# Order of the shared experts of chunk 2, its routing, and the first gathered block in a two-layer mixture-of-experts kernel

## What was changed

The shared experts of chunk 2 move behind the sorted tiles, so that the 2T shared tiles of chunks 2 and 3 follow each other there. The router of chunk 2 stays ahead of the sorted tiles, together with the normalisation of chunk 3, and the ranking and addressing of chunk 2 go into steps 1 to 3 of the first half's tiles, those of chunk 3 into steps 4 and 5, one or two steps later than before. The 8 gathered blocks of the first half are added in steps 18 to 25 rather than 15 to 22, and the adding of the second half's blocks is spread over the 2T shared tiles.

```diff
--- before.py
+++ after.py
@@ -177,8 +177,10 @@
...
     T = TILES[layer]
     SPLITS = T + E
+    FIRST = B // 2
     with ExitStack() as ctx:
         def sb(n, shape, dt):
             return ctx.enter_context(nc.sbuf_tensor(f"{name}_{n}", shape, dt))
@@ -251,17 +253,21 @@
         psy = sh.pair_a
         ps_results = sh.pair_a[:, 0]
 
-        def router_bank(c):
-            return sh.pair_a[:, 1] if c == B - 1 else sh.misc
+        def logits_bank(c):
+            return sh.bank if c == B - 1 else sh.misc
+
+        def route_bank(c):
+
+            return sh.misc[:, 0:P] if c < FIRST else sh.pair_a[:, 1, P * (c - FIRST):P * (c - FIRST + 1)]
 
         def psr(c):
-            return router_bank(c)[:, 0:TT * RC].rearrange("p (q c) -> p q c", c=RC)
+            return route_bank(c)[:, 0:TT * RC].rearrange("p (q c) -> p q c", c=RC)
 
         def ps_place(c):
-            return router_bank(c)[:, 64:64 + TT * E].rearrange("p (q e) -> p q e", e=E)
+            return route_bank(c)[:, 64:64 + TT * E].rearrange("p (q e) -> p q e", e=E)
 
         def ps_count(c):
-            return router_bank(c)[:, 96:96 + E]
+            return route_bank(c)[:, 96:96 + E]
 
         def before(c):
 
@@ -379,8 +385,7 @@
                 if last:
                     for c in range(B):
                         sp.wait_ge(combined, TT * (c + 1))
-                        if c == B - 1:
-                            sp.wait_ge(added, B)
+                        sp.wait_ge(added, c + 1)
                         sp.dma_start(out[:, TT * c:TT * (c + 1)], sh.x[:, TT * c:TT * (c + 1)]).then_inc(stored, 16)
                     sp.wait_ge(stored, 16 * B)
 
@@ -419,17 +424,21 @@
                     ln.made(pe, c)
                     if c == 0:
                         pe.wait_ge(router_split, 2)
-                    elif c == B - 1:
-                        pe.wait_ge(added, c)
-                    else:
+                    elif c <= FIRST:
                         pe.wait_ge(idx_made, c)
+                    if c == FIRST:
+                        pe.wait_ge(tab_made, 1)
                     for kt in range(KT):
-                        ins = split3(pe, router_bank(c)[0:RC], rw_hi[:, kt], rw_lo[:, kt], x_hi[c % 2][:, kt],
+                        ins = split3(pe, logits_bank(c)[0:RC], rw_hi[:, kt], rw_lo[:, kt], x_hi[c % 2][:, kt],
                                      x_lo[c % 2][:, kt], start=(kt == 0), stop=(kt == KT - 1))
                     ins.then_inc(logits_made, 1)
 
                 def turn_logits(c):
                     pe.wait_ge(logits_held, c + 1)
+                    if c == FIRST:
+                        pe.wait_ge(added, FIRST)
+                    elif c == B - 1:
+                        pe.wait_ge(neg_exp_made, c)
                     for q in range(TT):
                         ins = pe.transpose(psr(c)[:, q], logits[:, q * P:(q + 1) * P], sh.ident[0:RC, 0:RC])
                     ins.then_inc(logits_turned, 1)
@@ -478,7 +487,7 @@
                     pe.wait_ge(hid_lo_made, k + 1)
                     if t == 0 and c > 0:
                         pe.wait_ge(added, c)
-                    if t == 0 and c == B - 1:
+                    if t == 0 and c == FIRST:
                         pe.wait_ge(y_kept, 2 * PAIRS)
                     for q in range(TT):
                         rows = slice(q * P, (q + 1) * P)
@@ -539,7 +548,7 @@
                 if first:
                     for kt in range(KT):
                         ln.turn(pe, sh.bank, 0, kt)
-                for c in range(B - 1):
+                for c in range(FIRST):
                     router(c)
                     for t in range(T):
                         k = c * T + t
@@ -555,11 +564,14 @@
                             down(k - 1)
                         if t == 1:
                             ln.turn(pe, sh.bank, c + 1, 0)
-                down((B - 1) * T - 1)
-
-                pe.wait_ge(tab_made, 1)
+                down(FIRST * T - 1)
+                router(FIRST)
+                ln.turn(pe, sh.bank, B - 1, 0)
+
                 owners = []
+                pe.wait_ge(logits_held, FIRST + 1)
                 turn_rows(0)
+                ln.turn(pe, sh.bank, B - 1, 1)
                 for i in range(2 * PAIRS):
                     h, m = i // PAIRS, 2 * (i % PAIRS)
                     if i == PAIRS:
@@ -569,29 +581,32 @@
                     if i + 1 < 2 * PAIRS:
                         turn_rows(i + 1)
                     if i == 0:
+                        turn_logits(FIRST)
                         pe.wait_ge(w_split, SPLITS)
                     expand(i, owners[i])
+                    if i == 1:
+                        pe.wait_ge(logits_held, B)
                     if i >= 1:
                         turn_hidden(i - 1)
                     if i >= 2:
                         contract(i - 2, owners[i - 2])
                     if i == 0:
                         router(B - 1)
-                    if i == 1:
+                    if i == 2:
                         turn_logits(B - 1)
-                    if i == 3:
+                        rank_rows(FIRST)
+                    if i == 4:
                         rank_rows(B - 1)
                 turn_hidden(2 * PAIRS - 1)
                 contract(2 * PAIRS - 2, owners[2 * PAIRS - 2])
                 contract(2 * PAIRS - 1, owners[2 * PAIRS - 1])
 
-                for t in range(T):
-                    k = (B - 1) * T + t
+                for k in range(FIRST * T, B * T):
                     gate(k)
                     up(k)
-                    if t == 2 and not last:
+                    if k == (B - 1) * T + 2 and not last:
                         ln.turn(pe, sh.bank, B, 0)
-                    if t >= 1:
+                    if k > FIRST * T:
                         down(k - 1)
                 down(B * T - 1)
                 if not last:
@@ -607,10 +622,12 @@
 
                 def hold_logits(c):
                     act.wait_ge(logits_made, c + 1)
-                    act.activation(logits[:], router_bank(c)[0:RC], ACT.Copy).then_inc(logits_held, 1)
+                    act.activation(logits[:], logits_bank(c)[0:RC], ACT.Copy).then_inc(logits_held, 1)
 
                 def router_exps(c):
                     act.wait_ge(logits_turned, c + 1)
+                    if c == B - 1:
+                        act.wait_ge(idx_made, c)
                     if layer == 0:
                         act.activation(sig[:], psr(c)[:, :, 0:E], ACT.Exp, scale=-1.0).then_inc(neg_exp_made, 1)
                     else:
@@ -625,7 +642,7 @@
                     act.wait_ge(gate_made, k + 1)
                     if k >= 2:
                         act.wait_ge(hid_lo_made, k - 1)
-                    if k == (B - 1) * T:
+                    if k == FIRST * T:
                         for p in range(2):
                             act.wait_ge(y_stored[p], 16 * PAIRS)
                     act.activation(hid[:, k % 2], psg[k % 2], ACT.Silu).then_inc(act_made, 1)
@@ -662,6 +679,10 @@
                             ln.split_hi(act, sh.bank, c + 1, t - 1)
                         weights_hi(split, weights_by(k))
                         split = weights_by(k)
+                act.preload_act_table_set(EXP_SET)
+                ln.root(act, B - 1)
+                hold_logits(FIRST)
+                ln.split_hi(act, sh.bank, B - 1, 0)
 
                 def store_results(i):
                     h, m = i // PAIRS, 2 * (i % PAIRS)
@@ -701,19 +722,23 @@
                             act.wait_ge(y_stored[m % 2], 16 * (m // 2))
                         act.activation(ysb[:, m % 2, 0:n].rearrange("p j c -> p (j c)"), ps_results[:, 0:n * D],
                                        ACT.Copy).then_inc(y_kept, 1)
+                    if i == 0:
+                        ln.split_hi(act, sh.bank, B - 1, 1)
                     if i == 1:
+                        act.wait_ge(logits_turned, FIRST + 1)
                         hold_logits(B - 1)
-                    if i == 2:
+                        act.preload_act_table_set(EXP_SET)
+                        router_exps(FIRST)
+                    if i == 4:
                         act.preload_act_table_set(EXP_SET)
                         router_exps(B - 1)
-                for t in range(T):
-                    k = (B - 1) * T + t
-                    if t == 1 and not last:
+                for k in range(FIRST * T, B * T):
+                    if k == (B - 1) * T + 1 and not last:
                         act.preload_act_table_set(EXP_SET)
                         ln.root(act, B)
                     silu(k)
                     split_hid(k)
-                    if t == 2 and not last:
+                    if k == (B - 1) * T + 2 and not last:
                         ln.split_hi(act, sh.bank, B, 0)
                 if not last:
                     ln.split_hi(act, sh.bank, B, 1)
@@ -923,7 +948,11 @@
                             address(c)
```

(51 more changed lines are left out.)

## What the kernel has to compute

```python
x = x + 0.5 * L0_ffn(layernorm(x)); x = x + L0_attn(layernorm(x)); x = x + 0.5 * L0_ffn(layernorm(x))
x = x + 0.5 * L1_ffn(layernorm(x)); x = x + L1_attn(layernorm(x)); x = x + 0.5 * L1_ffn(layernorm(x))

def L0_ffn(xf):                       # 8 experts, top 2, expert width 176, shared width 352
    scores = sigmoid(xf @ gate_w.T)
    topk_w, topk_idx = top_k(scores, 2)
    topk_w = topk_w / (topk_w.sum(-1, keepdims=True) + 1e-20) * 2.5
    shared_out = silu(xf @ shared_wg.T) * (xf @ shared_wu.T) @ shared_wd.T
    h = silu(einsum('td,efd->etf', xf, exp_wg)) * einsum('td,efd->etf', xf, exp_wu)
    all_out = einsum('etf,edf->etd', h, exp_wd)
    picked = all_out[topk_idx, arange(T)[:, None]]
    return shared_out + (topk_w[..., None] * picked).sum(1)

def L1_ffn(x):                        # the same with softmax, shared width 704, and a gate on the shared part
    shared = (silu(x @ sh_gate_w.T) * (x @ sh_up_w.T)) @ sh_down_w
    probs = softmax(x @ router_weight.T)
    ...
    return out + sigmoid(x @ shared_gate_w.T) * shared
```

## Baseline

| what | value |
|---|---|
| median of 3 runs | 1707.46 us (1705.84 to 1711.09) |
| the profiled execution | 1706.79 us, span 1705.0 us |
| PE busy | 1410.9 us (83%) |
| DVE busy | 1004.3 us (59%) |
| ACT busy | 763.4 us (45%) |
| POOL busy | 355.0 us (21%) |
| PE, DVE, ACT busy from 240 to 260 us | 2.62, 9.76, 3.97 us |

### One profiled run, no edit

How to read it: one execution, slowest core, us unless ns; L and a number is a source line. 1 busy time by engine, 2 the same in 40 slices (tenths; PEclk the granted TensorE clock), 3 DMA queues, 4 the chain that set the end, 5 groups by cost and what they waited for, 6 DMA issues and landing times. The chain is left out here.

```text
span 1705.0 us, 26987 instructions
## 1 busy us (share of the span) xinstructions
PE 1410.9 (83%) x8268; PEld 1015.3 (60%) x8268; DVE 1004.3 (59%) x2620; ACT 763.4 (45%) x1439; POOL 355.0 (21%) x328
## 2 busy tenths in 40 slices
PE   4689856999999876988588989778989997789997
PEld 3479844444444355987467888543434333668996
DVE  5775545656554077645676645567666761775554
ACT  3444422545454343544343544226565664544542
POOL 0411342210110023232221132311101100211133
PEclk9799976989898788999799999769999998989998
DMA  5425436405130033452341453265042301332542
GB/s 175 142 81 171 134 99 103 80 3 76 31 47 2 29 113 120 155 158 91 107 139 61 137 153 101 70 75 77 16 62 35 42 2 38 123 106 62 174 158 96
DMA packets 104984, 155.36 MB, mean 91 GB/s; under 512 B 17233, under 2 KB 75489, under 8 KB 104849
## 3 DMA queue, kind: packets, MB, share of 16 engines
q1 hardware_dynamic: 65488, 95.41, 24.0%
q0 software_dynamic: 14272, 34.10, 6.4%
q10 hardware_dynamic: 25088, 24.12, 4.1%
HBM read 74.54 MB, written 53.22 MB: 75 GB/s over the span
## 5 line engine op out<-in xcount | busy, mean ns | idle before, releaser
L1458 ACT ACTIVATE a_probs<-pair_b 128x512 f32<-128x512 f32 (+3 forms) x512 | 234.4, 514 | 170.3 <-PE pair_b L1288 100.0
L394 POOL DMA_INDIRECT sorted_x<-rows,f_idx x128 | 131.2, 1025 | 438.0 <-DVE f_idx L787 403.8
L1281 PE MATMUL pair_b<-a_q_stack,a_k_stack 64*128 64x512 f32 (+3 forms) x512 | 192.6, 454 | 22.9 <-DMA a_q_stack<-a_max_lo 12.8
L406 POOL DMA_INDIRECT f_arena<-sorted_y,f_y_idx x128 | 125.0, 977 | 299.2 <-issue 174.7
L1268 PE MATMUL pair_a<-a_k_stack,a_q_stack 62*128 62x512 f32 (+3 forms) x334 | 149.0, 477 | 17.6 <-DVEq L1530 11.9
L68 PE MATMUL pair_a<-f_ws_hi,f_hid_hi 128*128 128x256 f32 x288 | 93.1, 323 | 64.6 <-DVE x L854 24.8
L1211 POOL TENSOR_TENSOR a_context<-a_heads,a_rden 128x512 f32<-128x512 f32 x32 | 40.9, 1278 | 501.4 <-ACT a_rden L1472 501.4
L1302 PE MATMUL bank<-a_probs,a_v_one 128*32 128x512 f32 (+3 forms) x1024 | 125.2, 564 | 5.3 <-ACT a_heads L1465 5.3
L68 PE MATMUL pair_b<-f_wr_hi,f_xt_hi 128*128 x368 | 129.3, 351 | 0.0
L637 ACT ACTIVATE f_hid_hi<-f_hid 128x512 fp32r<-128x512 f32 x72 | 45.5, 631 | 184.1 <-DVE f_hid L836 184.1
L1543 DVE TENSOR_REDUCE a_neg_max<-pair_a 128x1 f32<-128x512 f32 x170 | 110.1, 678 | 25.7 <-PE pair_a L1268 23.8
(11 more groups left out here) (248 smaller groups left out, 3425.2 us busy)
## 6 DMA issues: line engine op xcount, KB each, us to landing
f_arena<-sorted_x SPq DMA_DIRECT2D x184, 128.0 KB, 2.1
sorted_y<-f_hid ACTq DMA_DIRECT2D x88, 256.0 KB, 2.4
f_arena<-in_routed SPq DMA_DIRECT2D x32, 608.0 KB, 3.7
sorted_x<-zero SPq DMA_DIRECT2D x64, 128.0 KB, 1.9
a_q_stack<-a_qk_hi SPq DMA_DIRECT2D x64, 128.0 KB, 4.2
a_k_stack<-a_qk_hi SPq DMA_DIRECT2D x64, 128.0 KB, 4.6
f_arena<-in_shared SPq DMA_DIRECT2D x18, 384.0 KB, 3.4
a_q_stack<-a_qk_lo SPq DMA_DIRECT2D x32, 128.0 KB, 5.1
```

The source lines that it names most:

```text
L394: pool.indirect_dma_start(out=sh.sorted_x[k // HB], out_offset=bass.IndirectOffsetOnAxis(ap=idx[:, s, k:k + 1], axis=0), in_=sh.rows[:, c ...
L406: pool.indirect_dma_start(out=got[:, k % GOT, s], out_offset=None, in_=sh.sorted_y[h], in_offset=bass.IndirectOffsetOnAxis(ap=y_idx[:, s, ...
L1281: ins = pe.matmul(ps_scores[n % RING][:, lo:S], stack[1][rows, b % 2, 2 * g + pair, k * P:(k + 1) * P], stack[0][rows, b % 2, 2 * g + pair ...
L1458: act.activation(probs[:, u % PROBS, half, lo:S], ps_scores[n % RING][:, lo:S], ACT.Exp, scale=float(HD) ** -0.5).then_inc(b_taken, 1)
```

## Measured

Change in run time: -0.96%.

The changed kernel takes 1692.16 us (median of 4, 1691.34 to 1693.55) against 1708.89 us for the kernel before (median of 4, 1705.84 to 1711.09). The ratio is 0.9904, with a 95% interval from 0.9885 to 0.9923: it is faster by 1.0%, 17 us, where 34 us were forecast (1675 us; the forecast's own sum was 32 us). The profiled execution has a span of 1689.6 us.

A forecast was written before the change was run, and what follows sets the result against it. TensorE was taken to set the pace in sorted and shared tiles, with only waits changing; 18 + 22 + 12 - 10 - 10 = 32 us gained, so 1675 us, range 1658 to 1694.

The forecast's parts named there:

- the later addition: Step 15 of the sorted tiles: adding the first gathered block three steps later saves about 4.5 us a phase, 18 us.
- Moving the shared tiles of chunk 2: Chunk boundaries ahead of the sorted tiles: one of two per phase moves behind them, saving its 5.4 us wait, 22 us.
- idle time ahead of the sorted tiles: Layer 0, scatter of chunk 1 no longer covered: TensorE idles some 5 us more a phase, 10 us lost.
- The gathers at the end of a layer 0 phase: Three more shared tiles cover them, saving about 6 us in each of two phases, 12 us; layer 1 already covered.
- the price of two routings in the first steps: Steps 1 to 6: routing two chunks loads VectorE in small steps, costing 2 to 3 us a phase, 10 us.
- The strongest way to the other side: Routing in steps 1 to 6 delays TensorE 2 us each, four phases: 48 us, 1713 us; chance of slower 0.05.

## Afterwards

### Why the prediction was off by half

Each feed-forward phase goes through the rows sorted by expert in 24 steps, and there are four such phases. **The sign was right, the size was not.** The forecast was 1675 us, a gain of 34 us on 1709; measured were 1692.2 us, a gain of 17, near the upper end of the range of 1658 to 1694. The main cause of the measured gain is the later addition of the first gathered block: with that part alone the kernel took 1680.3 us against 1709.8 (ratio 0.9818), and with the new order of shared experts and routing alone it took 1719.7 us against 1710.2 (ratio 1.0040). The order, which is most of the diff, costs 7 to 12 us, and adding the first block three steps later gives 28 to 29.

**The later addition was put at 4.5 us a phase, 18 us.** The mechanism was right and the size too small. In step 15 of the kernel before, VectorE waited 7.11 us for the first gathered block (third phase). TensorE's own wait of up to 4.8 us was taken as the price, but it is only the part in which TensorE had nothing left to do. The step took 11.2 us in the first phase, against 4.3 with the addition moved; the step after it was shorter by 1.6 us, and the one behind that longer by 2.0. What came back was the whole wait, 27.9 us over four phases. The Trainium skill, page "TensorE: Matmul & The Clock Gate", in the table at its head, calls the queues of ScalarE and VectorE strict FIFO. The trace agrees: the low part of the sorted rows, on which TensorE hangs, starts only once the gathered block behind which it stands has been added.

**Moving the shared tiles of chunk 2 was put at 22 us gained, for one wait at a chunk boundary less per phase, and at 10 us lost, in layer 0, for idle time ahead of the sorted tiles that these shared tiles had covered.** The waits of the boundaries fell by 20.3 us (43.3 to 23.0), as forecast. The idle time came too, 4.7 us ahead of the tiles in each phase of layer 0, and 3.6 us in each phase of layer 1, where none was forecast. What was missed is on the good side, and it is two things. One is the wait of the router of chunk 2 for the low part of its chunk, 7.7 us in the first phase, which is 0.3 us now that a down product, with a wait of 3.8 us of its own, stands ahead of it (24.1 to 9.8 us for all routers). The other is the clock. The shared tiles of chunk 2 had run at a granted clock of 0.79 in the first phase, from 79 to 108 us:

```profile
79.00:108.00 29.00, 23.18 (x111) 0.79 0.22 69
```

Now they stand behind the sorted tiles, where the four phases show 0.94 to 1.00. From the last up product of chunk 1 to step 0, and again from the last expert product to the last shared one, the changed kernel takes 35.1 us less, where these two terms made 12 us. TensorE's idle time in these stretches fell from 57.9 to 38.5 us, and its busy time from 204.3 to 188.5 us.

**The gathers at the end of a layer 0 phase, which more shared tiles now cover, were put at 12 us, and measured 9.8.** From the last product to the last addition 7.6 us passed in the first phase, and 3.6 pass now. In layer 1 nothing is gained, as forecast.

**The step that failed is the price of two routings in the first steps, put at 2 to 3 us a phase, 10 us in all.** Steps 0 to 12 take 54.5 us more over four phases, 13.6 us each. The forecast had counted only small loads on VectorE, which was 59% busy in the page before. Half of the excess is idle time of TensorE, 38.4 us in these steps against 12.1. The other half is busy time, 216.5 us against 188.2, at a granted clock of 0.87 to 0.91 where it had been 1.00; only some 3 us of it are matmuls that were not there before. Three causes were found, by what removing each gave:

- About 15 us are the queue that loads rows. The counts of the second half are ready a step later, in step 6, and the zero rows, which are written behind each expert's rows and need these counts, are issued ahead of the rows of step 8. TensorE waited 2.5 to 3.5 us for these in each phase. With the zero rows behind the loads of one step later, the kernel took 1677.3 us against 1692.2, and steps 0 to 12 took 13.3 us less. Nothing of this stands in the diff: the order on that queue is unchanged, and only the time at which its wait is met has moved.
- About 10 us are the choice of experts. With the ranking operations of chunks 2 and 3 left out, and their choices copied from chunks 0 and 1, the time fell further to 1667.5 us, steps 0 to 12 by another 10.3 us, and step 2, that of chunk 2's choice, from 5.6 to 3.4 us. For chunk 3, TensorE's own ranking matmuls stand ahead of the next sorted rows and waited 8.2 us for the choice; with the copy they wait 0.8 us.
- Up to 6 us are the slow start. Behind the idle time ahead of the tiles the granted clock was 0.64 over 10 us, and matmuls took 0.49 us and not 0.32. Filling it with 30 unread matmuls raised the clock to 1.00 and cut steps 0 to 12 by 5.7 us, from 241.5. The kernel took 1671.2 us against 1677.3, which is not clear of the spread, and the profiled executions, with spans of 1671.0 and 1669.2 us, show no gain. The Trainium skill, page "TensorE: Matmul & The Clock Gate", section "What's actually happening", says that the throttled state is the default and activity releases it; these two traces agree, 0.64 behind idle time and 1.00 behind the filler.

These make some 29 of the 54.5 us. The rest, some 25 us, was taken away by no run. More than half of it is again busy time. With the zero rows later and the choice copied, these steps still took 231.2 us against 200.3, and 22.1 of these 30.9 us are busy time of TensorE, at a granted clock of 0.89 to 0.92. The slow start makes some 5 of the 22 us, and the routing matmuls of chunk 2 some 3. What keeps the clock below 1.00 in the other steps stays open. Candidates that the trace shows are the short waits that are left, the operations that weigh and address two chunks, and ScalarE's table loads of 1.28 us, one of which now stands ahead of the rows of step 2.

The sum that would have come true is 28 for the addition, 35 for the moved tiles and 10 for the end, less 55 for the first steps and 3 elsewhere: 15 us, as the spans show (1705.0 to 1689.6). That the time still fell inside the stated range is in part luck: terms put too low by 10 and 23 us made up for one put too low by 45 us on the other side.

**The strongest way to the other side** was routing that costs TensorE 2 us in each of six steps, 48 us, for 1713 us. A cost of that size came, 54.5 us, though nearly half of it as a lower clock and part of it as a wait for rows behind the six steps. The kernel is faster all the same, since the later addition and the moved tiles gave 28 us and 35 us where 18 and 12 stood in the sum.

### What to carry to other kernels

Price a wait of an in-order engine by the step that holds it against an undisturbed step (11.2 against 4.2 us here), and not by the idle time of the engine it feeds. When work moves, look at every queue that waits on its product, also those that the diff does not touch: a prefetch queue stands with everything behind its one blocked entry. And test the small part of a change alone: here adding the first gathered block three steps later gave 29 us, and the rest of the change took 12 of them back. Where a stage grows, read busy time and idle time apart: here nearly half of the growth was the same matmuls at a lower granted clock.

### What was not expected of the hardware

Twelve unread matmuls, 2.9 us of work in a gap of 4.7 us, left the first expansion of the first phase at 0.49 us a matmul. Thirty of them, spread so that hardly an idle microsecond stayed, brought it to 0.32 us. The added work delayed step 0 of the first phase by only 0.6 us (from 89.6 to 90.2 us), and lengthened the stretch from the router of chunk 2 to step 0 by 2.5 us over the four phases (33.4 to 35.9 us).
